# Routing of a batch inside the attention core, and a reordered preparation

**Profiler page.** How to read it: one execution, slowest core, us unless ns; L and a number is a source line. 1 busy time by engine, 2 the same in 40 slices (tenths; PEclk the granted TensorE clock), 3 DMA queues, 4 the chain that set the end, 5 groups by cost and what they waited for, 6 DMA issues and landing times. The chain is left out here.

```text
span 2828.6 us, 37778 instructions
## 1 busy us (share of the span) xinstructions
PE 2285.4 (81%) x12282; PEld 1088.8 (38%) x12282; DVE 2241.5 (79%) x4736; ACT 1587.5 (56%) x2440; POOL 1450.9 (51%) x1156
## 2 busy tenths in 40 slices
PE   3699999736994598898888988776699999844995
PEld 2133333434883233333333333233133333333884
DVE  5699999354876399999999999946599999354875
ACT  4177777503663565656646656424277777602663
POOL 5133332173443189889988998854112222263443
PEclk9599999857997699999999999997599999956998
DMA  2333432015763155555555555520200000014774
GB/s 70 102 117 111 142 128 86 18 51 188 236 226 135 44 181 179 175 186 173 176 184 178 183 181 174 179 82 19 79 20 28 24 26 20 2 42 168 234 231 171
DMA packets 126644, 349.91 MB, mean 124 GB/s; under 512 B 33072, under 2 KB 42480, under 8 KB 119536
## 3 DMA queue, kind: packets, MB, share of 16 engines
q1 hardware_dynamic: 115216, 324.14, 34.3%
q0 software_dynamic: 9984, 20.99, 2.0%
q10 hardware_dynamic: 1248, 2.36, 0.3%
HBM read 284.24 MB, written 63.18 MB: 123 GB/s over the span
## 5 line engine op out<-in xcount | busy, mean ns | idle before, releaser
L1809 POOL TENSOR_TENSOR ms_hc<-ms_hs,ms_Cs 128x1024 f32<-128x1024 f32 x256 | 620.1, 2442 | 61.6 <-DVE ms_hs L1775 31.3
L1527 PE MATMUL ms_psY<-ms_hc,identf 128*128 128x512 f32 x1024 | 509.9, 622 | 37.7 <-POOL ms_hc L1809 37.2
L1775 DVE TENSOR_TENSOR_SCAN ms_hs<-ms_dA,ms_psB 128x1024 f32<-128x1024 f32 x208 | 475.5, 2286 | 8.2 <-ACT ms_dA L1691 1.0
L694 ACT ACTIVATE f0c_probs<-f0c_ps 128x512 f32<-128x512 f32 x576 | 309.0, 600 | 128.1 <-PE f0c_ps L609 125.5
L694 ACT ACTIVATE f1c_probs<-f1c_ps 128x512 f32<-128x512 f32 x576 | 309.0, 600 | 113.7 <-PE f1c_ps L609 111.0
L1691 ACT ACTIVATE ms_dA<-ms_delta,ms_negA 128x1024 f32<-128x1024 f32 x208 | 235.0, 1141 | 131.2 <-DVE ms_hs L1775 131.1
L1527 PEld LDWEIGHTS ms_psY<-ms_hc,identf 128*128 128x128 f32 x1024 | 195.0, 197 | 249.3 <-issue 149.2
L1769 DVE TENSOR_TENSOR ms_psB<-ms_psB,ms_du 128x1024 f32<-128x1024 f32 x208 | 252.1, 1212 | 3.5 <-PE ms_psB L1517 2.5
L592 PE MATMUL f1c_ps<-f_KS,f_QS 48*128 48x512 bf16 (+3 forms) x768 | 216.6, 348 | 24.5 <-PEq L1947 19.0
L592 PE MATMUL f0c_ps<-f_KS,f_QS 48*128 48x512 bf16 (+3 forms) x768 | 216.2, 348 | 23.2 <-PEq L1947 18.0
L715 DVE CUSTOM_DVE_ANT_0 f1c_masked<-f1c_ps,f1c_cmask 128x384 f32<-128x384 f32 (+3 forms) x512 | 215.4, 487 | 3.1 <-PE f1c_ps L592 1.4
(11 more groups left out here) (425 smaller groups left out, 4511.7 us busy)
## 6 DMA issues: line engine op xcount, KB each, us to landing
ms_Cs<-c_rows SPq DMA_DIRECT2D x256, 512.0 KB, 4.4
f_experts<-expert_parts SPq DMA_DIRECT2D x46, 1536.0 KB, 7.2
ms_Bs<-c_rows SPq DMA_DIRECT2D x48, 512.0 KB, 3.8
token_rows<-f0c_zero SPq DMA_DIRECT2D x64, 272.0 KB
f_tokens<-token_rows SPq DMA_DIRECT2D x46, 272.0 KB, 2.9
expert_parts<-f0c_parts SPq DMA_DIRECT2D x8, 1536.0 KB, 7.6
f_QS<-q_parts SPq DMA_DIRECT2D x128, 48.0 KB
f_QS<-q_parts SPq DMA_DIRECT2D x192, 32.0 KB
```

The costliest lines, as they stand in the source:

```text
L694: act.activation(probs[:, hu, f % 3, 0:w], ps2[n % 3][:, 0:w], ACT.Exp, scale=DK ** -0.5).then_inc(s_ex, 1)
L1527: ins = pe.matmul(psY[:, hf], net.identf[:, :], hc[k % HCR][:, hf], start=(n == 0), stop=(n == NS - 1), skip_group_check=True)
L1775: dve.tensor_tensor_scan(hs[k % HSR][:, way], decay[:, way], fed[:, way], 0.0, ALU.mult, ALU.add).then_inc(s_sc, 1)
L1809: pool.tensor_tensor(hc[k % HCR][:, :], hs[k % HSR][:, :], Cs[k % CR][:, :], ALU.mult).then_inc(s_hc, 1)
```

**Starting point.**

| part of the profiled execution (2830.4 us, span 2828.6 us) | us from the span's start |
|---|---|
| preparation of the first FFN: first statistics to the core's first instruction | 19.2 to 100.7 |
| core of the first FFN, until its last row is normalized on VectorE | 100.8 to 541.4 |
| VectorE's last maxima of scores in that core | 505.1 |
| first transpose of the output phase | 542.2 |
| indices of batch 0 / last scattered write issued | 568.6 / 654.5 |
| first transpose of the MoE | 662.3 |

**Reference program.**

```python
def ffn(x):                                   # x: layernormed input, (B=4, S=1024, D=128)
    h = x + attention(rms_norm(x, norm1_w))   # rope on all of x, 16 heads of 8 in 4 groups, causal softmax, @ Wo
    return h + moe(rms_norm(h, norm2_w))

def moe(y):                                   # 8 experts, the 2 best of each token
    logits = y @ router_w + router_b
    topv, topi = top_k(logits, 2)
    topw = softmax(topv)
    return sum of topw * expert(y) over the two     # expert: (W2 y + b2) * silu(W1 y + b1), then W3

x = x + 0.5 * ffn(layernorm(x))
x = x + mamba_both_ways(layernorm(x))
x = x + 0.5 * ffn(layernorm(x))
```

**Patch.** The routing of a batch (projection, second norm, logits, ranks, places, scattered writes) is cut into steps that are put into slots of the core's rounds, one unit after the batch's last one; the core gets two rounds more, for batch 3. Its banks come out of the same three PSUM banks of pass 1. The scattered writes of batches 0 to 2 are issued by GpSimd in the core, those of batch 3 in the output phase, which keeps only them and the list of tiles. The clearing of the rows' home in DRAM, 64 writes in the first FFN, is moved from 4 for each of 16 units to 16 for each of the first 4. In the preparation the statistics run two batches ahead, all four products of rope are on VectorE, and U of batches 0 and 3 is made by VectorE instead of ScalarE.

```diff
 # attn_prep, VectorE
-                ch.link(dve.tensor_tensor(ra[:, :, half:D], y[:, :, 0::2], tab[:, 2, :, :], ALU.mult))
-                dve.wait_ge(s_yr, b + 1)
+                dve.tensor_tensor(ra[:, :, half:D], y[:, :, 0::2], tab[:, 2, :, :], ALU.mult)
+                ch.link(dve.tensor_tensor(rb[:, :, half:D], y[:, :, 1::2], tab[:, 3, :, :], ALU.mult))
...
+            def residual(b):
+                k = b % 2
+                dve.wait_ge(s_pow, b + 1)
+                for i in range(TB):
+                    ins = dve.tensor_scalar(net.U[:, b * TB + i, :], net.X[:, b * TB + i, :], scale[:, k, 0, i:i + 1],
+                                            bias[:, k, 0, i:i + 1], ALU.mult, ALU.add)
+                ins.then_inc(s_ud, 1)
             x_stats(0)
             tables()
+            x_stats(1)
+            residual(0)
             for b in range(NB):
-                if b + 1 < NB:
-                    x_stats(b + 1)
                 rope(b)
                 if b:
                     rest(b - 1)
+                if b + 2 < NB:
+                    x_stats(b + 2)
+            residual(NB - 1)
             rest(NB - 1)
 # attn_prep, GpSimd
-            for b in range(1, NB):
-                product(b)
-                if b + 1 < NB:
-                    scales(b + 1)
-                low(b - 1)
-            low(NB - 1)
+            for b in range(NB):
+                if b + 2 < NB:
+                    scales(b + 2)
+                low(b)
 # attn_prep, ScalarE
-                residual(b)
+                if b in (1, 2):
+                    residual(b)
 # attn_core
+    NROUND = NUNIT + 3
...
+        AT = {("A", 0): 0, ("A", 1): 2, ("H", 0): 8, ("H", 1): 10, ("power",): 12, ("normed", 0): 18, ("normed", 1): 20,
+              ("Y", 0): 24, ("Y", 1): 26, ("L",): 32, ("ranks",): 34, ("picks",): 36, ("exp",): 38, ("R",): 42}
+        SEND = 52
+        BANKED, BY_ACT = ("A", "H", "Y", "L", "R"), ("A", "Y")
+        def steps(u, q):
+            out = []
+            for b in range(NB):
+                d = SLOTS * (u - GROUPS * (b + 1) - 1) + q
+                out += [(b,) + step for step, at in AT.items() if at == d]
+            return out
+        def sends(u, f):
+            out = []
+            for b in range(NB - 1):
+                d = SLOTS * (u - GROUPS * (b + 1) - 1) + HPG * f - SEND
+                if 0 <= d < HPG * TB and d % HPG == 0:
+                    out.append((b, d // HPG))
+            return out
 # attn_core, GpSimd
+            def send(b, i):
+                if i == 0:
+                    pool.wait_ge(s_ix, b + 1)
+                    if prepare and b == 0:
+                        pool.wait_ge(s_zst, 16 * 2 * NPAIR)
+                for k in range(2):
+                    home = bass.IndirectOffsetOnAxis(ap=idx[:, k, i:i + 1], axis=0)
+                    pool.indirect_dma_start(out=net.arena[:, :], out_offset=home, in_=y[:, i, :],
+                                            in_offset=None).then_inc(net.s_ar[b % 2], 16)
...
-            for u in range(NUNIT):
+            for u in range(NROUND):
                 for f in range(NF):
+                    for q in range(HPG * f, HPG * f + HPG):
+                        for b, step, *_ in steps(u, q):
+                            if step == "power":
+                                power(b)
+                    for b, i in sends(u, f):
+                        send(b, i)
+                    if u >= NUNIT:
+                        continue
 # attn_core, SyncE
-                    for c in range(4):
-                        clear_rows(4 * u + c)
+                    if u < 4:
+                        for c in range(16):
+                            clear_rows(16 * u + c)
 # attn_core, TensorE (ScalarE copies A and Y, VectorE reads H, L and R)
+            def route(b, step, *half):
+                n = number[(b, step) + half]
+                bank = ps1[n % ROWS]
+                await_turn(pe, n - ROWS)
+                if step == "A":
+                    await_turn(pe, number["unit", GROUPS * (b + 1) - 1, h])
+                    # 4 transposes of AO
+                elif step == "H":
+                    await_turn(pe, number[b, "A", h])
+                    # 4 products with Wo
+                elif step == "Y":
+                    pe.wait_ge(s_y, 2 * b + h + 1)
+                    # 4 transposes of y
+                elif step == "L":
+                    await_turn(pe, number[b, "Y", 1])
+                    # 8 products with router_w
+                else:
+                    pe.wait_ge(s_pk, b + 1)
+                    # 9 products that count the picks before each token
 # attn_core, VectorE
+            STEP = {"H": project, "normed": normed, "L": logits, "ranks": ranks, "picks": picks, "R": locate}
...
                     if q == TURN_P and 1 <= u <= NUNIT:
                         norm_unit(u - 1, 1)
+                    for b, step, *half in steps(u, q):
+                        if step in STEP:
+                            STEP[step](b, *half)
                     if fill_at(u, q) < NFILL:
                         reduce_fill(fill_at(u, q))
 # attn_out, GpSimd: batch 3 alone
-            power(0)
-            for b in range(NB):
-                if b + 1 < NB:
-                    power(b + 1)
-                pool.wait_ge(s_ix, b + 1)
...
+            for i in range(TB):
+                for s in range(2):
+                    home = bass.IndirectOffsetOnAxis(ap=net.idx[:, s, i:i + 1], axis=0)
+                    pool.indirect_dma_start(out=net.arena[:, :], out_offset=home, in_=net.rows[:, i, :],
+                                            in_offset=None).then_inc(net.s_ar[(NB - 1) % 2], 16)
```

More of the change, by code:

```diff
@@ L255, in scales @@
                 pool.wait_ge(s_var, b + 1)
-                if b >= 2:
-                    pool.wait_ge(s_u, b - 1)
+                if b == 2:
+                    pool.wait_ge(s_xn, 1)
+                    pool.wait_ge(s_ud, 1)
+                elif b == 3:
+                    pool.wait_ge(s_u, 1)
                 half_power = net.mhalf[:, :].rearrange("p (o i) -> p o i", o=1).to_broadcast([P, 2, TB])
@@ L453, in rounds @@
                         number["maxima", u + 1] = len(number)
-                    if q in (TURN_O, TURN_P) and u:
+                    if q in (TURN_O, TURN_P) and 1 <= u <= NUNIT:
                         number["unit", u - 1, int(q == TURN_P)] = len(number)
+                    for step in steps(u, q):
+                        if step[1] in BANKED:
+                            number[step] = len(number)
                     if fill_at(u, q) < NFILL:
@@ L460, in attn_core, with turns_copied, turns_read, await_turn @@
         number = rounds()
+        by_act = [len(key) > 1 and key[1] in BY_ACT for key in number]
+        def turns_copied(n):
+            return sum(by_act[0:n + 1])
+        def turns_read(n):
+            return n + 1 - turns_copied(n)
+        def await_turn(eng, n):
+            if by_act[n]:
+                eng.wait_ge(s_p1a, turns_copied(n))
+            else:
+                eng.wait_ge(s_p1r, turns_read(n))
         def turned_maxima(n):
@@ L652, in turn_unit, with place @@
                     ins = pe.transpose(ps1[n % ROWS][:, i * P:(i + 1) * P], oT[:, c:c + P], net.identf[:, :])
+                ins.then_inc(s_p1f, 1)
+            def place(bank):
+                out = bank[:, 0:TB * NE].rearrange("p (i e) -> p i e", e=NE)
+                pe.matmul(out, net.trib[:, :], pick[:, :, :], start=True, stop=False, skip_group_check=True)
+                for i in range(TB - 1):
+                    n = TB - 1 - i
+                    pe.matmul(out[:, i + 1:TB, :], net.oneb[:, :], pick[:, i:i + 1, :].to_broadcast([P, n, NE]),
+                              start=False, stop=False, skip_group_check=True)
+                return out
@@ new lines, in route @@
+            def route(b, step, *half):
+                if step not in BANKED:
+                    return
+                n = number[(b, step) + half]
+                bank = ps1[n % ROWS]
+                h = half[0] if half else 0
+                await_turn(pe, n - ROWS)
+                if step == "A":
+                    await_turn(pe, number["unit", GROUPS * (b + 1) - 1, h])
+                    for i in range(4):
+                        ins = pe.transpose(bank[:, i * P:(i + 1) * P], net.AO[:, b * TB + 4 * h + i, :], net.identf[:, :])
+                elif step == "H":
+                    await_turn(pe, number[b, "A", h])
+                    for i in range(4):
+                        c = (4 * h + i) * P
+                        ins = pe.matmul(bank[:, i * P:(i + 1) * P], aoT[:, c:c + P], net.w["Wo"][:, :], start=True, stop=True)
+                elif step == "Y":
+                    pe.wait_ge(s_y, 2 * b + h + 1)
+                    for i in range(4):
+                        ins = pe.transpose(bank[:, i * P:(i + 1) * P], y[:, 4 * h + i, 0:D], net.identf[:, :])
```

(110 more changed lines are left out.)

170 lines of the change are left out of this document (47 added, 123 removed).

**Forecast.** VectorE and TensorE in lockstep were taken to bound the core, GpSimd's scattered writes the output phase. Per FFN -63 - 8 + 44 + 5 = -22; twice, plus 4: -40 us, 2790 us, range 2755 to 2820.

**After the run.** The edit cost 0.82% of the run time.

The changed kernel takes 2856.23 us (median of 5 runs, 2850.88 to 2856.91), the kernel before beside it 2830.32 us: a ratio of 1.0082, 95% interval 1.0065 to 1.0099. It is slower, by 25.9 us as the medians go and by about 23 us as the ratio does.

| stretch | before, us | after, us | difference |
|---|---|---|---|
| preparation, FFN 1 / FFN 2 | 81.6 / 82.2 | 81.8 / 81.7 | +0.2 / -0.5 |
| core, FFN 1 / FFN 2 | 440.6 / 441.3 | 524.6 / 516.8 | +84.0 / +75.5 |
| core's end to the first MoE transpose, FFN 1 / FFN 2 | 120.9 / 122.3 | 52.5 / 52.5 | -68.4 / -69.8 |
| first MoE transpose of FFN 1 to the preparation of FFN 2 | 1272.4 | 1277.5 | +5.1 |

A forecast was written before the change was run, and what follows sets the result against it.

The forecast's parts named there:

- 16 us had been allowed: Attention core, three batches routed before the last score reduction: 44 us for VectorE plus 5 us for masking delay and TensorE.
- The shrinking of the output phase: Output phase behind the core: three of four batches of writes and routing leave, 120 us becomes about 57, gain 63 per FFN.
- VectorE's work: Attention core: a routed batch costs VectorE 14.5 us with the split in halves, 44 us for three batches.
- The step that failed: Attention core: 5 us added per FFN for writes delaying GpSimd's masking and TensorE's own 8 us a batch.
- The rival of the prediction: Attention core: routing stalls the lockstep, core grows by 80 us per FFN, time 2848 us; slower was given 0.07.
- the two additions: Attention core: VectorE's and TensorE's added routing work, put at 14.5 and 8 us a batch.
- The second step that failed: Preparation: last residual leaves ScalarE, rope's wait for GpSimd goes, VectorE's residual of batch 0 gives 2 us back; 8 us gained.
- The denser clearing: First FFN's first four units of the core: clearing of rows four times as dense adds perhaps 4 us.

**Why the prediction was wrong.**

The forecast was 2790 us, faster by 40 us; measured were 2856.23 us, slower by 25.9 us as the medians go. The main cause: routing a batch inside the core costs 24.4 us there, where 16 us had been allowed, so three batches cost an FFN's core 73 us, more than the 68 to 70 us that the output phase gives back. Of the 24.4 us, 14.3 are VectorE's own routing work, on an engine that was already busy 73.45 of 76.48 us in three units, and 10.1 us are new idle time of the same engine. With 5.6 us of VectorE's 14.3 us of routing work a batch left out and all of TensorE's kept, the kernel took 2816.94 us and was faster than before (ratio 0.9930, 0.9912 to 0.9948); the longest step on VectorE fell from 3.5 to 0.7 us by the same edit, so a part of this may be the step's length and not the work. Of the 66 us between forecast and result, about 57 lie in the two cores, 16 in the two preparations and 5 in the code between them that the change leaves alone; the output phases gave 12 us more than forecast.

Point by point:

- The shrinking of the output phase was right. 63 us per FFN were forecast, and 68.4 and 69.8 us came, since three of four batches of writes by GpSimd left a phase that those writes bound.
- VectorE's work was sized right: 14.5 us a batch forecast, 14.3 measured.
- The step that failed is the sentence that added 5 us per FFN for TensorE's routing work and for the delay of the masks, that is 1.7 us a batch; it measured 10.1 us. The forecast had the two engines in lockstep, busy 336.4 and 334.2 of 350 us, and then let TensorE's added work, put at 8 us a batch, run beside VectorE's for next to nothing. Its busy time grew by 12.0 us a batch, some of that at the lower clock, and the waits went both ways: TensorE waited 8.6 us for VectorE in three units and VectorE 11.6 us for TensorE, where it had been 0.8 and 2.0 us. Added up instead of overlapped, VectorE's 14.3 and TensorE's 12.0 us are 26.3 us, near the 24.4 measured.
- Two edits took a part of the 10.1 us away. VectorE's steps laid into small pieces, with the writes moved, brought the three units from 100.88 to 96.42 us; leaving out three quarters of TensorE's transposes and products brought them to 98.31 us. In the two units that hold the steps, over all batches, these edits saved 11.8 and 17.7 us, and both together 27.3 us, so most of what each saves is its own. With both, VectorE still idled 8.7 us in three units (3.0 before); the cause of that rest stays open.
- The rival of the prediction, that the two additions add up instead of overlapping and the core grows by 80 us per FFN, was close to what happened: the cores grew by 84.0 and 75.5 us. That its time of 2848 us is near the measured one is in part luck: the 16 us that the preparations did not gain and the 12 us that the output phases gave beyond the forecast nearly cancel. A slower kernel had been given a chance of 7%.
- Of the 10.1 us, 3.0 lie in the unit that holds the writes (28.73 us against 25.42 before): GpSimd's masks come late between them, and TensorE waited 2.2 us for masks in three units. 7.1 us lie in the two units that hold the steps.
- A cost that the forecast had not named: TensorE's granted clock, 1.00 in these units before, averaged 0.95 and 0.87 in the two units with the steps in the second FFN. Being one of two levels, it was at 0.50 for about 2 x (0.05 x 33.13 + 0.13 x 39.02) = 13.5 us of that batch. 16 value products took 1.93 us at 0.50 and 1.07 us at 1.00. The lower clock does not always lengthen a unit: the first of the two units had a clock of 1.00 in the first FFN and 0.95 in the second, and took 33.13 us in both (all three units: 0.95 and 0.93, 100.99 and 100.88 us). No run held the clock up in the other unit, so how much of the idle time it explains there stays open; the small pieces shortened TensorE's longest wait for VectorE from 3.0 to 0.7 us in the second FFN and the clock still fell to 0.88.
- The second step that failed: the preparation was forecast to gain 8 us per FFN and gained nothing (+0.2 and -0.5 us). The engines did finish earlier, GpSimd by 4.7 us, but SyncE issues 32 loads one by one from 72 to 95 us in both kernels, and a store that the phase waits for stands behind them in its list. The forecast had not looked at SyncE's list. With the old preparation put back the kernel took 2855.38 us (ratio 1.0065 to the kernel before, where the changed kernel had 1.0082). That the loads end the phase is read from the timelines; no run moved them.
- The denser clearing was forecast at 4 us and cost 7: the maxima came back from DRAM late and TensorE waited 6.1 us for them. With 11 clearings a unit instead of 16 the wait was 0.7 us and the kernel took 2849.33 us.

The Trainium skill, "Perfetto Trace Analysis", section "Optimization Strategy", says that a kernel whose most-contended engine changes over time may gain from interleaving its regimes. The trace of this case sets a condition on that: the output phase was bound by GpSimd, which fits the rule, but the routing brought along is VectorE's, and VectorE, busy 336.4 of 350 us, is the most-contended engine of the stretch that took it in.

**What to carry to other kernels.**

Before work is moved under another stage, ask of every engine in the work, not only of the one that bound the old place, whether the new place has idle time for it: in this core, where VectorE was busy 96% of the time, 5.6 us less work in shorter steps made three units 6.5 us shorter. Where two engines near their limits pass a few buffers back and forth, price an insertion on both of them near their sum rather than their maximum: here 14.3 and 12.0 us of added busy time came to 24.4 us. And when two edits are run together to see whether their gains add up, keep everything else of both as it was alone, here the place of the writes. For the end of a phase, read the list of the engine that issues the transfers before crediting a gain to the compute engines.

**What the runs showed of the hardware.**

TensorE's clock fell in the middle of a busy stretch. The kernel before had 1.00 in every unit after the first of either core. In the changed kernel 2.98 us without an instruction, between matmuls, were followed by windows at 0.50 from 440 to 444 us.

Products on VectorE with two inputs in SBUF took 0.68 us alone and 2.61 us beside GpSimd's subtractions. Timeline of both engines in the preparation of the changed kernel:

```profile
64.13 2.29 POOL L280 TENSOR_TENSOR f0p_qp<-f0p_qr,f0p_qp 128x1024 bf16<-128x1024 f32 x1 [4.24 <-ACT f0p_qp L356]
66.38 2.57 POOL L283 TENSOR_TENSOR f0p_kp<-f0p_kr,f0p_kp 64x1024 bf16<-64x1024 f32 x1
...
63.75 0.68 DVE L214 TENSOR_TENSOR f0p_rb<-f0p_xn,f0p_tab 128x512 f32<-128x512 f32 x1
64.35 2.61 DVE L215 TENSOR_TENSOR f0p_ra<-f0p_xn,f0p_tab 128x512 f32<-128x512 f32 x1
66.89 2.61 DVE L216 TENSOR_TENSOR f0p_rb<-f0p_xn,f0p_tab 128x512 f32<-128x512 f32 x1
```

Each of the two slow products ends about 0.55 us after a GpSimd operation does, as if it had waited for that operation and then run. So the fourth product that the change gave to VectorE cost 2.6 us in this batch, the last; in the first three it took 0.68 us. The Trainium skill, "SBUF — State Buffer", section "SBUF: two separate sides", says that a VectorE operation with two SBUF inputs and a GpSimd operation that reads SBUF exclude each other for a whole instruction; the rows here agree (2.61 us against 0.68).

SyncE needed 22.9 us to issue 32 loads, 0.7 us each on average, and that time stood near the end of a phase of 82 us.
